# Four GNN layers in one kernel: the own rows of stages B and D move from VectorE to ScalarE

## The chip, the cores and the metric

One core of one Trainium2 chip runs the whole program in one launch. The metric is the device time of one execution in microseconds (us); the median of three timed runs is given. A profiled execution of the same program is the source of every row below. The engines are TensorE (PE, matmuls and transposes), VectorE (DVE), ScalarE (ACT), GpSimd (POOL, which here issues every indirect gather and scatter) and SyncE (SP, which issues the plain DMAs). Each engine runs its own instructions in order and waits on semaphores that others raise.

## What is computed

A node table x of 100000 x 64 and 25000 edges (src, dst, sorted by dst) go through four graph layers, each with a layer norm in front and a residual behind it:

```python
h = maximum(layernorm(x), 0);  x = x + L0(h, edge_attr, src, dst)   # attention over edges, segment softmax
h = maximum(layernorm(x), 0);  x = x + L1(h, src, dst)              # degree-normed sum, linear, + h
h = maximum(layernorm(x), 0);  x = x + L2(h, edge_index)            # two GCN convs with self loops, + h
h = maximum(layernorm(x), 0);  x = x + L3(h, edge_index)            # two GCN convs, relu(. + h)
# gcn_conv: xw = x @ W;  out[d] = sum over edges s->d of dis[s]*dis[d]*xw[s], plus the self loop;  + b
```

Every conv sums rows of source nodes into destination rows. A self loop adds the node's own row, scaled.

## The kernel before

**Two streams of work share the engines.** One works on the slots of edges ("mn_" names): 196 tiles of 128 slots x 64 features, 25 groups (`GROUPS`, n) of 8 tiles (the last of 4), so a group is a tile of 128 x 512. It goes through six stages A to F, each a pass over all 25 groups: A ends the attention layer, B is L1, C and D are the two convs of L2, E and F those of L3. The other works on the nodes ("node_" names) in units of 512 columns that need no slot (L2 and L3 on them are local), in steps called ticks. A tick does one step of up to six units at once. `node_ticks` says which tick stands in which iteration of the slot loop: in B and D 0.72 ticks for each group, so most iterations (here: one group number of one stage) hold a tick, and about two in seven hold none. The last groups of a stage hold none either (`QUIET`). Units below 25 (`LOCALS`) are rows that later stages gather; their ticks also copy four kinds of rows out (`local_copy` on ScalarE, L1343; `keep_local` on SyncE, L1153). These ticks fill stage A and the first ten iterations of B.

**One group of B or D.** GpSimd gathers 8 tiles of source rows into one of four ring buffers (`mn_ring`, L529); it runs ahead until the ring is full. VectorE scales them (B, L1561) or adds the group's own rows to them (D, L1566, out of `keep`). TensorE transposes (L1918), VectorE sums along the segments with a scan (L1581, `mn_total`), TensorE multiplies with the weights (product: L1928 and L1929 in B, L1933 in D), ScalarE evicts (`mix`, L2019 or L2021), TensorE transposes back (L1949). One iteration later VectorE adds the residual (L1634) and centers (L1602, L1604), ScalarE squares (L2004), VectorE reduces (L1648), ScalarE makes 1/std (L2009, L2012) and VectorE normalises into `mn_h` (L1658).

**Own rows.** The next stage gathers from a table that holds this stage's rows, and adds each node's own row. So `normalise` ends in B and D with a multiplication of h by the factor of each row, `f2m`, into the group's part of `keep` (L1662, one VectorE instruction of 128 x 512), which raises the semaphore `row`. SyncE waits for `row` in `store` and writes `keep` to the table (L1806); at the end of a stage GpSimd's first gather of the next waits for all these stores. In C and E the own rows are made on ScalarE instead, by `own_rows` (L2030): eight activations of 128 x 64, each with its column of `f2m` as the scale, read from PSUM (`bank[7]`).

**What orders the work.** The order on each engine is that of the code. VectorE in an iteration of B or D, group g: scan(g), finish(g-1) (residual, centering), gather_sum(g+1), variance(g-1), normalise(g-1), and then the tick's own operations. ScalarE: begin(t) (L1320, L1305), squares(g-1), mix(g), deviation(g-1), then the rest of the tick, which ends with L1378, L1326 twice and, in ticks of local units, copies L1343. SyncE: keep_local of the tick, the small operands of the next group, store(g-1) (own rows, the residual L1814, in D also h, L1817), the residual of the next group (`mn_rin`, L1795), then the tick's loads and writes (L1145, L1161). GpSimd: gathers alone, then the final scatter.

Of the kernel before, what the change touches and what calls it, by code (L numbers as in the profile page):

```python
# [11 lines left out]
ACT = mybir.ActivationFunctionType  # L12
# [5 lines left out]
F = 64  # L18
# [1441 lines left out]
def main_phase(K):  # L1460

    nc, A, C, D, bank = K["nc"], K["A"], K["C"], K["D"], K["bank"]
    R = 4
    with Phase(nc) as ctx:
# [7 lines left out]
        total, h = sb("total", 2), sb("h", 2)  # L1472
# [17 lines left out]
        def tiles(g):  # L1490
            return 2 * pairs_of(g)
# [24 lines left out]
        def at(st, g):  # L1516
            return STAGES.index(st) * n + g
# [24 lines left out]
        def h_uses(i, k):  # L1542

            return sum(1 for j in range(i) if j % 2 == k and order[j][0] in "AD")

        with nc.Block() as block:
            @block.vector
            def _(v):
                def gather_sum(st, g):

                    i = at(st, g)
                    k = i % R
                    w = w_of(g)
                    here = ring[:, k, 0:w]
                    if st == "A":
                        v.wait_ge(s["fcol_in"][i % 2], 32 * fcol_uses(i))
                        v.tensor_tensor(here, of_group(keep, g), fcol[:, i % 2, 0:w], ALU.mult).then_inc(s["gs"], 1)
                        return
                    v.wait_ge(s["fetched"][k], gathers(i))
                    if st == "B":  # L1560
                        v.tensor_tensor(rows3(ring[:, k, :], g), rows3(ring[:, k, :], g), scale(C["osc"], g), ALU.mult) \  # L1561
                            .then_inc(s["gs"], 1)
                    else:
                        if st in "DF":
                            v.wait_ge(s["row"], i - 2 * n + 1)
                        v.tensor_tensor(here, here, of_group(keep, g), ALU.add).then_inc(s["gs"], 1)  # L1566

                def scan(st, g):
# [82 lines left out]
                def normalise(st, g):  # L1651
                    i = norm_at(st, g)
                    w = w_of(g)
                    v.wait_ge(s["rstd"], i + 1)
                    if st == "D" or st == "A" and g >= 2:
                        v.wait_ge(s["h_kept"][at(st, g) % 2], 16 * h_uses(at(st, g), at(st, g) % 2))
                    hb = h[:, at(st, g) % 2, :]
                    v.scalar_tensor_tensor(rows3(hb, g), rows3(cent[:, i % 2, :], g), 0.0, wide(rstd[:, i % 2, :], g),  # L1658
                                           ALU.max, ALU.mult).then_inc(s["h"], 1)
                    v.wait_ge(s["h"], i + 1)  # L1660
                    if st in "BD":
                        v.tensor_tensor(group3(keep, g), rows3(hb, g), scale(C["f2m"], g), ALU.mult) \  # L1662
                            .then_inc(s["row"], 1)
                    if st != "D":
                        v.tensor_tensor(x[:, i % 3, 0:w], x[:, i % 3, 0:w], hb[:, 0:w], ALU.add).then_inc(s["res"], 1)
# [331 lines left out]
            @block.scalar  # L1997
            def _(act):
                act.preload_act_table_set("natural_log_exp_and_others")
                begin, rest = node_scalar(K, nd, act)  # L2000

                def squares(i, g):
                    act.wait_ge(s["cent"], i + 1)
                    act.activation(square[:, 0, 0:w_of(g)], cent[:, i % 2, 0:w_of(g)], ACT.Square) \  # L2004
                        .then_inc(s["squared"], 1)

                def deviation(i, g):
                    act.wait_ge(s["var"], i + 1)
                    act.activation(lnv[:, 0, 0:tiles(g)], var[:, 0, 0:tiles(g)], ACT.Ln, bias=C["eps"][:, 0:1],  # L2009
                                   scale=1.0 / F).then_inc(s["lnv"], 1)  # L2010
                    act.wait_ge(s["lnv"], i + 1)
                    act.activation(rstd[:, i % 2, 0:tiles(g)], lnv[:, 0, 0:tiles(g)], ACT.Exp, scale=-0.5) \  # L2012
                        .then_inc(s["rstd"], 1)

                def mix(i, st, g):
                    act.wait_ge(s["product"], i - n + 1)
                    w, layer = w_of(g), "CDEF".find(st)
                    if st == "B":
                        act.activation(mixed[:, 0, 0:w], bank[6][:, 0:w], ACT.Copy).then_inc(s["mixed"], 1)  # L2019
                    else:  # L2020
                        act.activation(mixed[:, 0, 0:w], bank[6][:, 0:w], ACT.Relu if st in "CE" else ACT.Identity,  # L2021
                                       bias=C["bias"][:, layer:layer + 1]).then_inc(s["mixed"], 1)

                def own_rows(st, g):
                    i = at(st, g)
                    act.wait_ge(s["back"], i + 1)
                    act.wait_ge(s["gs"], i + 1)
                    for j in range(tiles(g)):
                        t = 2 * GP * g + j
                        last = act.activation(keep[:, t * F:t * F + F], bank[7][:, j * F:j * F + F], ACT.Copy,  # L2030
                                              scale=C["f2m"][:, t:t + 1])
                    last.then_inc(s["row"], 1)

                for i, (st, g) in enumerate(order):
                    if st == "A" and g > 0:
                        squares(norm_at(st, g - 1), g - 1)
                    if st in "CE" and g > 0:
                        own_rows(st, g - 1)
                    if g < n - 1:
                        for t in ticks[i][:1]:  # L2040
                            begin(t)
                    if st in "BD" and g > 0:
                        squares(norm_at(st, g - 1), g - 1)
                    inside = st in INSIDE and g < n - 1 and len(ticks[i]) > 0
                    if st in "BD" and not inside:
                        mix(i, st, g)
                    if st in NORMS and g > 0:
                        deviation(norm_at(st, g - 1), g - 1)
                    if st in "CEF" and not inside:
                        mix(i, st, g)  # L2050
                    if st in "CE" and g == n - 1:
                        own_rows(st, g)
                    if st in NORMS and g == n - 1:
                        squares(norm_at(st, g), g)
                        deviation(norm_at(st, g), g)
                    for t in ticks[i]:
                        if g == n - 1 or t > ticks[i][0]:
                            begin(t)
                        rest(t, partial(mix, i, st, g) if inside and t == ticks[i][0] else None)


# [23 lines left out]
```

## Time and profile before

| | us |
|---|---|
| median of three runs (2444.17 to 2448.79) | 2447.31 |
| the profiled execution | 2450.44 |
| its span, first to last instruction | 2448.7 |
| stage B, first scan to the first gather of C | 847 to 1111 |
| stage C | 1111 to 1378 |
| stage D | 1378 to 1661 |
| stage E | 1661 to 1929 |
| stage F, with the scatter behind it | 1929 to 2449 |

The stages are read from the gathers: the first one of a stage can't start before the last row of the stage before it is stored. Ahead of B lie the preparation and stage A. The four slices at the end of the profile, some 245 us, hold only GpSimd's scatter of the result. No engine is busy for more than 75% of the span (VectorE 1846.2 us, TensorE 1785.8, GpSimd 1781.5, ScalarE 1376.5), so each stage must be read for itself.

### The profile page before, as it was taken

How to read it: one execution, taken by the hardware profiler on the slowest of the kernel's cores; microseconds unless marked ns; L12 is line 12 of the kernel's file. 1: busy time of each engine (PE TensorE's matmuls, PEld its weight loads, DVE VectorE, ACT ScalarE, POOL GpSimd, SP SyncE). 2: the span in 40 equal slices, each digit the busy share in tenths (PEclk: the TensorE clock that was granted, in tenths of full speed). 3: DMA queues.
4: the chain of work that ended last, by engine and by line, in shares of the span. 5: the costliest groups of instructions: out<-in, count | busy, mean ns of one | idle time of the engine just before them, and what ended most of it. 6: DMA issues, size and time to landing. Idle time of an engine off the chain costs nothing.

```text
span 2448.7 us, 26381 instructions
## 1 busy us (share of the span) xinstructions
PE 1785.8 (73%) x6414; PEld 873.7 (36%) x6414; DVE 1846.2 (75%) x3016; ACT 1376.5 (56%) x3086; POOL 1781.5 (73%) x1776
## 2 busy tenths in 40 slices
PE   3888888864998588878999878778999788860000
PEld 1433333322444243433444334433444344430000
DVE  6999998746888478986999688886999799960000
ACT  2766767632887365546888655546888666620000
POOL 6777777776777777736777577756777577777776
PEclk9999999985999799978999888988999899975555
DMA  2344443225776354433444356553444455440000
GB/s 71 90 124 133 124 122 96 71 75 131 229 242 215 117 172 133 137 115 105 129 127 128 107 167 185 178 179 110 128 129 128 117 133 142 122 139 23 22 22 20
DMA packets 223229, 302.24 MB, mean 123 GB/s; under 512 B 78896, under 2 KB 85165, under 8 KB 222952
## 3 DMA queue, kind: packets, MB, share of 16 engines
q1 hardware_dynamic: 166632, 249.64, 30.8%
q0 software_dynamic: 56448, 50.92, 11.4%
q8 instruction: 56, 0.92, 0.2%
q14 instruction: 93, 0.76, 0.1%
HBM read 156.13 MB, written 144.91 MB: 123 GB/s over the span
## 4 chain that ended last, share of the span: by engine, by line
DVE 22%; POOL 21%; issue 14%; PE 11%; ACT 6%; DMA 2%; DVEq 0%; POOLq 0%; SPq 0%; ACTq 0%
POOL mn_ring L529 13%; POOL out_dram L1889 8%; PE bank L1197 5%; DVE node_h L1407 5%; DVE mn_total L1581 4%; DVE node_x L1431 2%; DVE node_h L1452 1%; DVE mn_ring L1566 1%; ACT node_square L1326 1%; PE bank L1191 1%; DVE node_mean L1414 1%; ACT node_std L1310 1%; PE bank L1206 1%; PE bank L1201 1%; DVE mn_scaled L1597 1%
## 5 line engine op out<-in xcount | busy, mean ns | idle before, releaser
L529 POOL DMA_INDIRECT mn_ring<-slot_rows,addr_i x980 | 975.7, 996 | 395.0 <-issue 294.4
L1197 PE MATMUL bank<-node_x,center 128*128 128x512 f32 x492 | 251.6, 626 | 96.8 <-DVE node_h L1407 93.4
L1326 ACT ACTIVATE node_square<-bank 128x512 f32<-128x512 f32 x246 | 145.8, 593 | 224.0 <-PE bank L1197 224.0
L1206 PE MATMUL bank<-node_h,wconv 128*128 128x512 f32 x492 | 266.2, 624 | 0.3 <-DVE mn_sums L1719 0.3
L529 POOL DMA_INDIRECT found<-node_table,look_i x196 | 210.9, 1076 | 75.2 <-issue 63.1
L1201 PE MATMUL bank<-node_square,mean 128*128 128x512 f32 x492 | 262.0, 615 | 2.9 <-ACT node_std L1305 2.2
L529 POOL DMA_INDIRECT xin<-in_x_dram,src_i x192 | 196.0, 1021 | 64.4 <-issue 57.9
L529 POOL DMA_INDIRECT xin<-in_x_dram,dst_i x192 | 196.0, 1021 | 58.5 <-issue 58.5
L1889 POOL DMA_INDIRECT out_dram<-keep,scat_i x196 | 192.7, 983 | 62.4 <-issue 62.4
L1211 PE MATMUL bank<-node_act,wconv 128*128 128x512 f32 x442 | 230.2, 603 | 3.5 <-ACT node_act L1320 3.5
L1320 ACT ACTIVATE node_act<-bank,bias 128x512 f32<-128x512 f32 x246 | 170.2, 692 | 89.7 <-PE bank L1206 89.7
L1407 DVE SCALAR_TENSOR_TENSOR node_h<-bank,node_std 128x512 f32<-128x512 f32 x246 | 168.2, 684 | 54.6 <-ACT node_std L1310 52.8
L1305 ACT ACTIVATE node_std<-bank,eps 128x512 f32<-128x512 f32 x246 | 171.9, 699 | 21.0 <-PE bank L1201 20.6
L1581 DVE TENSOR_TENSOR_SCAN mn_total<-same,mn_total,bank 128x512 f32<-128x512 uint8 x120 | 150.1, 1251 | 26.9 <-PE bank L1918 26.9
L1197 PEld LDWEIGHTS bank<-node_x,center 128*128 128x128 f32 x492 | 83.6, 195 | 211.9 <-DVE node_x L1431 152.4
L719 PE MATMUL bank<-fr_s_lo,fr_s_hi 128*128 128x392 f16 x392 | 138.4, 353 | 27.7 <-ACT fr_d_h L800 18.9
L1310 ACT ACTIVATE node_std<-node_std 128x512 f32<-128x512 f32 x246 | 154.8, 629 | 5.3
L1201 PEld LDWEIGHTS bank<-node_square,mean 128*128 128x128 f32 x492 | 95.3, 198 | 135.9 <-issue 121.1
L800 ACT ACTIVATE fr_d_h<-fr_d_far,w 128x128 f16<-128x128 f16 x392 | 135.9, 394 | 6.4
L721 PE MATMUL bank<-fr_d_lo,fr_d_h 128*128 128x392 f16 x392 | 137.7, 351 | 0.0
L1933 PE MATMUL bank<-mn_scaled,wconv 128*128 128x512 f32 (+1 forms) x200 | 115.4, 661 | 29.9 <-DVE mn_scaled L1597 29.9
L723 PE MATMUL bank<-fr_d_lo,fr_d_h 128*128 128x392 f16 x392 | 136.9, 349 | 0.0
(337 smaller groups left out, 3809.8 us busy)
## 6 DMA issues: line engine op xcount, KB each, us to landing
out_dram<-node_rows SPq DMA_DIRECT2D x98, 256.0 KB
mn_rin<-res SPq DMA_DIRECT2D x96, 256.0 KB, 3.7
slot_rows<-node_rows SPq DMA_DIRECT2D x96, 256.0 KB
slot_rows<-keep SPq DMA_DIRECT2D x96, 256.0 KB
mn_fcol<-f_rows SPq DMA_DIRECT2D x192, 128.0 KB
res<-mn_x SPq DMA_DIRECT2D x72, 256.0 KB, 3.1
node_x_in<-in_x_dram SPq DMA_DIRECT2D x64, 256.0 KB, 2.9
mn_ring<-slot_rows,addr_i POOLq DMA_INDIRECT x980
```

The lines of the kernel that those rows point to most:

```text
L529: return eng.indirect_dma_start(out=dest, out_offset=None, in_=table, in_offset=bass.IndirectOffsetOnAxis(ap=index, axis=0))
L1197: pe.matmul(bank[i][:, :], C["center"][:, :], src, start=True, stop=True).then_inc(s["centered"][i], 1)
L1201: pe.matmul(bank[4][:, :], C["mean"][:, :], nd.square[:, i - 1, :], start=True, stop=True) \
L1206: pe.matmul(bank[5 if i == 2 else 1][:, :], C["wconv"][:, 2 * i - 4, :], nd.h[i][:, u % 2, :], start=True, stop=True) \
L1211: pe.matmul(bank[5 if i == 2 else 1][:, :], C["wconv"][:, 2 * i - 3, :], nd.act[i][:, 0, :], start=True, stop=True) \
L1305: act.activation(nd.std[:, i - 2, :], bank[4][:, :], ACT.Ln, bias=C["eps"][:, 0:1]) \
L1310: act.activation(nd.std[:, i - 2, :], nd.std[:, i - 2, :], ACT.Exp, scale=-0.5).then_inc(s["rstd"][i], 1)
L1320: act.activation(nd.act[i][:, 0, :], bank[5 if i == 2 else 1][:, :], ACT.Relu, bias=C["bias"][:, 2 * i - 4:2 * i - 3]) \
L1326: act.activation(nd.square[:, i - 1, :], bank[i][:, :], ACT.Square).then_inc(s["squared"][i], 1)
L1407: v.scalar_tensor_tensor(h, bank[i][:, :], 0.0, nd.std[:, i - 2, :], ALU.max, ALU.mult).then_inc(s["h"][i], 1)
L1581: v.tensor_tensor_scan(total[:, i % 2, 0:w], of_group(C["same"], g), source, 0.0 if g == 0 else total[:, 1 - i % 2, W - 1:W], ALU.mult, AL ...
L1889: gp.indirect_dma_start(out=K["out"], out_offset=bass.IndirectOffsetOnAxis(ap=C["scat"][:, t:t + 1], axis=0), in_=keep[:, t * F:t * F + F] ...
```

## The change

In B and D the multiplication into `keep` leaves VectorE for all groups up to g = 22 (`normalise` keeps it for the last two). ScalarE's `own_rows` takes it over: it now reads h, waits for `h`, and is called at the end of the iteration, behind all of the tick's activations, for group g-1. `normalise` gets a wait on `row` from its third group on, since h has two buffers that ScalarE now reads later, and `gather_sum` waits for `row` in all stages.

```diff
--- before.py
+++ after.py
@@ -1561,8 +1561,7 @@
                         v.tensor_tensor(rows3(ring[:, k, :], g), rows3(ring[:, k, :], g), scale(C["osc"], g), ALU.mult) \
                             .then_inc(s["gs"], 1)
                     else:
-                        if st in "DF":
-                            v.wait_ge(s["row"], i - 2 * n + 1)
+                        v.wait_ge(s["row"], i - 2 * n + 1)
                         v.tensor_tensor(here, here, of_group(keep, g), ALU.add).then_inc(s["gs"], 1)
 
                 def scan(st, g):
@@ -1654,11 +1653,13 @@
                     v.wait_ge(s["rstd"], i + 1)
                     if st == "D" or st == "A" and g >= 2:
                         v.wait_ge(s["h_kept"][at(st, g) % 2], 16 * h_uses(at(st, g), at(st, g) % 2))
+                    if st in "BD" and g >= 2:
+                        v.wait_ge(s["row"], at(st, g) - n - 1)
                     hb = h[:, at(st, g) % 2, :]
                     v.scalar_tensor_tensor(rows3(hb, g), rows3(cent[:, i % 2, :], g), 0.0, wide(rstd[:, i % 2, :], g),
                                            ALU.max, ALU.mult).then_inc(s["h"], 1)
                     v.wait_ge(s["h"], i + 1)
-                    if st in "BD":
+                    if st in "BD" and g >= n - 2:
                         v.tensor_tensor(group3(keep, g), rows3(hb, g), scale(C["f2m"], g), ALU.mult) \
                             .then_inc(s["row"], 1)
                     if st != "D":
@@ -2023,11 +2024,15 @@
 
                 def own_rows(st, g):
                     i = at(st, g)
-                    act.wait_ge(s["back"], i + 1)
+                    if st in "CE":
+                        act.wait_ge(s["back"], i + 1)
+                    else:
+                        act.wait_ge(s["h"], norm_at(st, g) + 1)
                     act.wait_ge(s["gs"], i + 1)
+                    source = bank[7] if st in "CE" else h[:, i % 2, :]
                     for j in range(tiles(g)):
                         t = 2 * GP * g + j
-                        last = act.activation(keep[:, t * F:t * F + F], bank[7][:, j * F:j * F + F], ACT.Copy,
+                        last = act.activation(keep[:, t * F:t * F + F], source[:, j * F:j * F + F], ACT.Copy,
                                               scale=C["f2m"][:, t:t + 1])
                     last.then_inc(s["row"], 1)
 
@@ -2057,6 +2062,8 @@
                         if g == n - 1 or t > ticks[i][0]:
                             begin(t)
                         rest(t, partial(mix, i, st, g) if inside and t == ticks[i][0] else None)
+                    if st in "BD" and 0 < g < n - 1:
+                        own_rows(st, g - 1)
 
 
 # ---- launch: one core; inputs and outputs as the reference has them ----
```

VectorE in stage B, an early iteration without a tick, before (the names in brackets behind "waits" are semaphores, `fr_u_x2` is one whose number was used under that name earlier):

```order
L1561 TENSOR_TENSOR mn_ring<-mn_ring,osc 128x512 [waits fr_u_x2]
L1648 TENSOR_REDUCE mn_var<-mn_square 128x8 [waits mn_squared]
L1658 SCALAR_TENSOR_TENSOR mn_h<-mn_cent,mn_rstd 128x512 [waits mn_rstd]
L1662 TENSOR_TENSOR keep<-mn_h,f2m 128x512 [waits mn_h]
L1665 TENSOR_TENSOR mn_x<-mn_x,mn_h 128x512
L1581 SCALAR_TENSOR_TENSOR mn_total<-same,mn_total,bank 128x512 [waits mn_total,mn_back,mn_turned]
```

And in the changed kernel at the same place:

```order
L1561 TENSOR_TENSOR mn_ring<-mn_ring,osc 128x512 [waits fr_u_x2]
L1647 TENSOR_REDUCE mn_var<-mn_square 128x8 [waits mn_squared]
L1659 SCALAR_TENSOR_TENSOR mn_h<-mn_cent,mn_rstd 128x512 [waits mn_row,mn_rstd]
L1666 TENSOR_TENSOR mn_x<-mn_x,mn_h 128x512 [waits mn_h]
L1580 SCALAR_TENSOR_TENSOR mn_total<-same,mn_total,bank 128x512 [waits mn_total,mn_back,mn_turned]
```

The row into `keep` is gone, the addition behind it (`res`) takes over the wait for h, and the normalisation waits for `row` as well.

ScalarE in stage B, a late iteration, from the end of one tick into the next one, before (numbers behind names are buffers; `node_act2` and `node_std` belong to the next tick's begin, `mn_` rows to the slots):

```order
L1378 ACTIVATE node_x2<-bank0 128x512
L1326 ACTIVATE node_square<-bank3 128x512
L1326 ACTIVATE node_square<-bank2 128x512
L1320 ACTIVATE node_act2<-bank5,bias 128x512
L1305 ACTIVATE node_std<-bank4,eps 128x512
L2004 ACTIVATE mn_square<-mn_cent 128x512
L2019 ACTIVATE mn_mixed<-bank6 128x512
L2009 ACTIVATE mn_lnv<-mn_var,eps 128x8
```

And in the changed kernel at the same place:

```order
L1378 ACTIVATE node_x2<-bank0 128x512
L1326 ACTIVATE node_square<-bank3 128x512
L1326 ACTIVATE node_square<-bank2 128x512
L2035 ACTIVATE keep<-mn_h,f2m 128x64 x8
L1320 ACTIVATE node_act2<-bank5,bias 128x512
L1305 ACTIVATE node_std<-bank4,eps 128x512
L2005 ACTIVATE mn_square<-mn_cent 128x512
L2020 ACTIVATE mn_mixed<-bank6 128x512
```

Eight pieces stand between the last square of a tick and the first activation of the next. On TensorE, GpSimd and SyncE the order of instructions is the same as before.

## Rows read from the trace of the kernel before

**Rows 1.** Chain that ended last, shares by line, within stage B, then stage D.

```profile
by line: issue 11.8%; DVE mn_total L1581 8.3%; DVE node_h L1407 7.1%; DVE mn_h L1658 6.3%; DVE mn_x L1665 5.9%; PE bank L1929 4.8%; PE bank L1928 4.4%; DVE mn_x L1634 4.2%; DVE mn_cent L1604 4.2%; DVE mn_mean L1602 4.2%; DVE mn_var L1648 3.
...
by line: POOL mn_ring L529 60.8%; issue 20.5%; DMA mn_ring<-slot_rows,addr_i 3.5%; DVE mn_total L1581 1.8%; DVE mn_var L1648 1.3%; PE bank L1211 1.3%; DMA slot_rows<-keep 1.1%; PE bank L1933 1.1%; DVE mn_h L1658 0.9%; DVE mn_cent L1604 0.9%
```

**Rows 2.** GpSimd's gathers of C, then D: count, busy, mean ns, idle before.

```profile
L529 POOL DMA_INDIRECT mn_ring<-slot_rows,addr_i x196 | 192.1, 980 | 98.2 <-issue 59.4 <-DMA slot_rows<-keep 38.8
...
L529 POOL DMA_INDIRECT mn_ring<-slot_rows,addr_i x196 | 201.1, 1026 | 75.0 <-issue 59.1 <-DMA slot_rows<-keep 15.6 <-PE bank L1918 0.3
```

**Rows 3.** VectorE in one late tick iteration of B: start, duration, operation.

```profile
984.36 1.27 DVE L1581 TENSOR_TENSOR_SCAN mn_total<-same,mn_total,bank 128x512 f32<-128x512 uint8 x1
...
990.37 0.69 DVE L1658 SCALAR_TENSOR_TENSOR mn_h<-mn_cent,mn_rstd 128x512 f32<-128x512 f32 x1 [0.61 <-ACT mn_rstd L2012]
991.10 0.69 DVE L1662 TENSOR_TENSOR keep<-mn_h,f2m 128x512 f32<-128x512 f32 x1
991.71 0.69 DVE L1665 TENSOR_TENSOR mn_x<-mn_x,mn_h 128x512 f32<-128x512 f32 x1
...
996.29 1.27 DVE L1581 TENSOR_TENSOR_SCAN mn_total<-same,mn_total,bank 128x512 f32<-128x512 uint8 x1
```

**Rows 4.** ScalarE in the same iteration and the next; idle before, releaser in brackets.

```profile
985.19 0.60 ACT L1326 ACTIVATE node_square<-bank 128x512 f32<-128x512 f32 x1 [0.26 <-PE bank L1197]
...
988.42 0.63 ACT L2004 ACTIVATE mn_square<-mn_cent 128x512 f32<-128x512 f32 x1 [0.66 <-DVE mn_cent L1604]
...
997.12 0.60 ACT L1326 ACTIVATE node_square<-bank 128x512 f32<-128x512 f32 x1 [0.26 <-PE bank L1197]
1000.35 0.63 ACT L2004 ACTIVATE mn_square<-mn_cent 128x512 f32<-128x512 f32 x1 [2.63 <-DVE mn_cent L1604]
```

**Rows 5.** ScalarE in stage C, the 64-column pieces and what stands around them.

```profile
1162.65 0.58 ACT L1326 ACTIVATE node_square<-bank 128x512 f32<-128x512 f32 x1
1163.46 1.74 ACT L2030 ACTIVATE keep<-bank,f2m 128x64 f32<-128x64 f32 x8 [0.22 <-PE bank L1949]
1165.04 0.74 ACT L1320 ACTIVATE node_act<-bank,bias 128x512 f32<-128x512 f32 x1
1165.61 0.75 ACT L1305 ACTIVATE node_std<-bank,eps 128x512 f32<-128x512 f32 x1
```

**Rows 6.** GpSimd in D: gathers beside VectorE's multiplication, first, a long one, last.

```profile
1412.11 0.94 POOL L529 DMA_INDIRECT mn_ring<-slot_rows,addr_i  x1 [0.30 <-issue]
...
1618.50 1.30 POOL L529 DMA_INDIRECT mn_ring<-slot_rows,addr_i  x1 [0.30 <-issue]
...
1629.41 1.07 POOL L529 DMA_INDIRECT mn_ring<-slot_rows,addr_i  x1 [0.30 <-issue]
```

**Rows 7.** VectorE's multiplications while D's gathers run: count, busy, mean ns, idle before.

```profile
L1662 DVE TENSOR_TENSOR keep<-mn_h,f2m 128x512 f32<-128x512 f32 x21 | 14.5, 692 | 0.7
```

**Rows 8.** GpSimd: the first and the last gather of D, the first of E.

```profile
1377.87 0.94 POOL L529 DMA_INDIRECT mn_ring<-slot_rows,addr_i  x1 [15.56 <-DMA slot_rows<-keep]
...
1637.10 1.32 POOL L529 DMA_INDIRECT mn_ring<-slot_rows,addr_i  x1 [0.30 <-issue]
1661.06 1.19 POOL L529 DMA_INDIRECT mn_ring<-slot_rows,addr_i  x1 [22.64 <-DMA slot_rows<-keep]
```

**Rows 9.** Waits in D: who waited for whom, us in total, times, longest.

```profile
DVE mn_ring L1566 <- DMA mn_ring<-slot_rows,addr_i: 16.3, 10, 3.2
```

**Rows 10.** SyncE's queue in an early tick iteration of B: start, issue time.

```profile
860.96 0.32 SPq L1806 DMA_DIRECT2D slot_rows<-keep  x1
...
863.23 4.94 SPq L1153 DMA_DIRECT2D slot_rows<-node_rows  x4
```

**Rows 11.** ScalarE in early B: a tick's last copy, the next tick's first.

```profile
867.23 0.60 ACT L1343 ACTIVATE node_rows<-bank 128x512 f32<-128x512 f32 x1
...
872.23 0.58 ACT L1343 ACTIVATE node_rows<-bank 128x512 f32<-128x512 f32 x1
```

**Rows 12.** Chain of the end of A: landing of a store of local rows.

```profile
828.06 2.06 DMA slot_rows<-node_rows
```

## The prediction

> **What bounds the kernel now.** I read the stages one by one, since no engine is busy for more than 75% of the span. First the chain of work that ended last, cut to stages B and D [rows 1]. In B its shares are spread over a loop of VectorE, TensorE and ScalarE (scan, product, h, x, centering), with VectorE's lines in front and no GpSimd line among the large ones: B waits for computing. In D 60.8% of the chain are gathers and another 20.5% the "issue" gaps between them: D waits for GpSimd. The reader should see that the same edit meets two different limits.
>
> That D is GpSimd's can be seen twice more. From its first gather at 1377.87 to the end of its last at 1638.42 us [rows 8] GpSimd has 196 gathers and nearly no idle but the 0.30 us in front of each (59.1 us; the 15.6 us is the wait ahead of the first) [rows 2]. And VectorE waits for a landing gather ten times, 16.3 us in total [rows 9]. A faster VectorE alone would only wait more there.
>
> **VectorE in B: what is removed.** In a late tick iteration h starts at 990.37, the multiplication at 991.10, the addition behind it at 991.71 [rows 3]. The first step of 0.73 us holds the wait for h, the second of 0.61 us is one instruction's pace. Without the multiplication the addition inherits the wait, so 0.61 us goes per group. Twenty-three groups (g = 0 to 22) lose it: 14.0 us is the most that B can give. In D no addition follows, and the next instruction doesn't need h, so there 0.73 us goes.
>
> **ScalarE in B: what is added.** Stage C shows the pieces: eight from 1163.46, and the next activation at 1165.04, so they hold the engine for 1.58 us [rows 5]. There they read PSUM, here SBUF; One starts 0.20 us behind the other and lasts some 0.34 us (1.74 less seven steps). I take the same pace, with 2.7 us, eight pieces without overlap, as the far end. The Trainium skill, "ScalarE: Activation LUTs", section "What ACT_TABLE_LOAD costs", speaks against small pieces: a fixed 186 ns, 93 ns more for a pointer operand, and some 93 ns of overlap; as an estimate from it eight pieces of 64 columns take 1.9 us, and by that each late tick iteration would gain about 0.25 us instead of 0.5 and the sum would be 2 us smaller. The trace's 1.58 us decides.
>
> Where do they lie? Behind the tick's last square, ScalarE today waits: from the square at 985.19 to the square of the slots at 988.42 pass 3.23 us, which end with a wait of 0.66 us for VectorE's centering [rows 4]. With the pieces this becomes about 0.5 (square to next start) + 1.58 + twice 0.57 (the steps of L1320 and L1305 when nothing holds them, 1165.04 to 1165.61 [rows 5]) = 3.22 us. So the slack is used up almost exactly: the path over ScalarE gets no longer, and the loop from square to square (985.19 to 997.12, 11.93 us [rows 4]; the scans say the same, 984.36 to 996.29 [rows 3]) still loses VectorE's 0.61 us between h and the addition. I book 0.5, since the pieces may be a little slower from SBUF (0.33 if they take 1.85 us). In an iteration without a tick ScalarE waits 2.63 us before its next square [rows 4], and the pieces hide whole: 0.61 us.
>
> By the table of ticks, late B has 14 of the 23 iterations (g = 10 to 23): eight with a tick, six without. 8 x 0.5 + 6 x 0.61 = 7.7 us gained; the ends are 5.7 and 8.5.
>
> **SyncE's queue in early B.** The first nine iterations have ticks of local units, and here a moved wait costs. `store` waits for `row`; so far VectorE raised it in the middle of the iteration, now ScalarE raises it behind the whole tick. Behind that wait stand in SyncE's queue the residual's store and load, the tick's load, and then the next tick's stores of local rows, whose buffers ScalarE needs free for its next copies. One iteration: the tick's last copy starts at 867.23 [rows 11]; plus 0.48 to the next start and 1.58, the rows are ready at 869.3. From that store to the first local store SyncE needs 2.27 us (860.96 to 863.23 [rows 10]), and a store of local rows lands in 2.06 us [rows 12]: 873.6. ScalarE's first copy of the next tick starts at 872.23 now [rows 11]. It would wait 1.4 us, and 1/std of the node stream, VectorE and the transposes stand behind it; less the 0.61 us, such an iteration loses 0.8. This takes two iterations with ticks in a row: three of the nine. The other six gain some 0.4 (ScalarE is fuller here). 3 x 0.8 - 6 x 0.4 = 0. The ends: a gain of 5.5 us if the queue never holds anybody, and a loss of 6 if the wait is half as long again and spreads to the neighbours.
>
> B: -7.7 us. GpSimd doesn't stop that: the chain of B holds no gather among its large lines [rows 1].
>
> **D.** VectorE's 0.73 us doesn't count while GpSimd sets the pace; but the multiplication itself slows GpSimd. A gather takes 0.94 us undisturbed [rows 8]; 24 gathers of D run beside one of the 21 multiplications [rows 7], the first at 1412.11, the last at 1629.41, some as long as 1.30 [rows 6]. Over the 24, the time above 0.94 us sums to 5.3 us (summed from the stage's timelines of both engines). All of D's 196 are 196 x (1.026 - 0.94) = 16.9 us above, C's 7.8 [rows 2], so 5.3 fits in. I take 4.5, as some gathers will slide under other such operations; the ends are 0 and 5.3. The Trainium skill, "SBUF — State Buffer", section "SBUF: two separate sides", has a port pair that VectorE and GpSimd share as an exclusive lock, where the loser fully blocks, and ScalarE outside of it. The trace agrees that there is a collision, but at 0.22 us for each gather beside one, not at VectorE's 0.69.
>
> Behind the last gather (1638.42 to 1661.06 [rows 8]) three multiplications go (2.2 us at most), but SyncE's small operand for the last groups is now queued behind a store that waits for ScalarE, up to 1.8 us late. I book -0.5. D: -5.0.
>
> **Nothing else.** A, C, E, F keep their instructions; they start earlier. The new wait of `normalise` is for rows two groups back, made an iteration earlier. The wait in `gather_sum` is for rows of the stage before.
>
> **Sum.** 7.7 + 0 + 4.5 + 0.5 = 12.7 us off the profiled execution of 2450.44, 2437.7. The median stands 3.1 lower, so 2434.6. The ends: all gains, 8.5 + 5.5 + 5.3 + 2.2 = 21.5, 2425.8; all losses, -5.7 + 6 + 0 + 1.8 = 2.1 slower, 2449.4.
>
> **The rivals.**
> 1. D keeps its pace: the stretched gathers only meet other VectorE operations. For it: the additions and the scaling of D stretch gathers too. Against: there is one such operation less per group. 7.7 + 0.5 = 8.2 off: 2439.
> 2. SyncE's queue never holds ScalarE in early B. For it: part of the 2.27 us is the load's own wait for TensorE, which will be over by then. Against: the landing alone is 2 us. All nine iterations gain 0.5: 12.7 + 4.5 = 17.2 off, 2430.
> 3. The gain of B is lost in that queue: every early tick iteration waits like the three, 7 x 1.1 - 2 x 0.6 = 6.5, and D gives 2: 7.7 - 6.5 + 2 = 3.2 off, 2444.
> 4. Slower: ScalarE becomes the bound. If the pieces take over 2.2 us (0.27 each), the path square to square grows by more than the 0.61 that VectorE gives. At 2.7 us late tick iterations lose 0.5 (8 x 0.5), early ones 1.5 (7 x 1.5), the eight without tick gain 0.6 each, D stands: 4.0 + 10.5 - 4.8 = 9.7 slower, 2457. Against: C's pieces [rows 5].
> 5. A gather beside a multiplication really waits for all of it, and the 0.22 us is only what overlapped: 21 x 0.69 = 14.5 in D, 22.7 off with the rest, 2424.6. This is what the full lock of the Trainium skill's page would do. Against: the 16.9 us are all that D has, for some 90 operations of that kind.
>
> **How the numbers follow.** Forecast 32%, rivals 20, 20, 15, 8 and 5%. A measurement of this kernel can tell about 0.2%, 4.9 us, from no change: below 2442.4 is faster, above 2452.2 slower. The forecast and rivals 1, 2 and 5 lie below, 77%, of which I give 7 to the middle for their spread; rival 3 lies in the middle, rival 4 above, with 2% for delays of which no row tells, taken from the middle. Faster 0.70, same 0.20, slower 0.10. The range runs from 2425 (the good ends) to 2448 (rival 3 and most of the bad ends); rival 4 and half of rival 5 are out.
>
> **What would show it.** Late B: scans 11.4 us apart instead of 11.93, and 0.6 us closer without a tick. Eight pieces in 1.6 to 1.85 us. Early B: L1343 waiting for a DMA about three times, 1 to 2 us each. D: gathers with a mean near 1003 ns, VectorE waiting more than 16.3 us for them. C and E as long as before. I am wrong if the late scans stay 11.9 apart (ScalarE or TensorE took over), if D's mean stays at 1026, or if C, E or F change by more than 2 us.

## The result and the profile after

The changed kernel takes 2462.84 us (median of nine runs, 2457.55 to 2466.38), the kernel before in the same comparison 2445.16: a ratio of 1.0071, 95% interval 1.0059 to 1.0082. It is slower by 0.7%, where 2434.6 was predicted. The profiled execution took 2461.01 us. That is 10.6 us above the one before, of the 17.7 us between the medians: the profiled execution before lies 5.3 us above its median, the one after 1.8 below.

The page of the changed kernel begins with its span and the busy time of the engines:

```profile
span 2459.2 us, 26830 instructions
...
PE 1793.6 (73%) x6414; PEld 873.1 (36%) x6414; DVE 1820.8 (74%) x2970; ACT 1461.4 (59%) x3454; POOL 1779.5 (72%) x1776
```

VectorE lost 25 us of work (1846.2 before), ScalarE gained 85 (1376.5 before), and the span grew. So the stages must be read apart. The boundaries are starts of VectorE's scans (stage B, groups 1, 10 and 24) and of GpSimd's gathers, as in [rows 8]; all columns are us.

| | up to B's first scan | early B, scan 1 to 10 | late B, scan 10 to 24 | B's end, to C's first gather | C | D's gathers | D's end, to E's first gather | E | rest |
|---|---|---|---|---|---|---|---|---|---|
| before | 847.4 | 99.8 | 144.2 | 14.0 | 267.1 | 260.6 | 22.6 | 267.8 | 519.8 |
| after | 845.3 | 113.7 | 137.6 | 14.1 | 265.0 | 260.6 | 28.4 | 267.5 | 521.4 |
| difference | -2.1 | +13.9 | -6.6 | 0 | -2.1 | 0 | +5.7 | -0.3 | +1.5 |

Late B gained, early B and D's end lost, D's gathers stood. The columns in which the instructions are the same as before move by up to 2.1 us here, so a single number of that size says nothing. The columns add up to some 10 of the 10.6 us between the profiled executions; the other 7 us between the medians are not placed by them.

**Late B.** VectorE and then ScalarE in a late tick iteration (start, duration; idle before and its releaser in brackets). This answers to [rows 3] and [rows 4].

```profile
994.98 1.27 DVE L1580 TENSOR_TENSOR_SCAN mn_total<-same,mn_total,bank 128x512 f32<-128x512 uint8 x1
...
1001.30 0.69 DVE L1659 SCALAR_TENSOR_TENSOR mn_h<-mn_cent,mn_rstd 128x512 f32<-128x512 f32 x1 [0.61 <-ACT mn_rstd L2013]
1002.03 0.69 DVE L1666 TENSOR_TENSOR mn_x<-mn_x,mn_h 128x512 f32<-128x512 f32 x1
...
1006.62 1.27 DVE L1580 TENSOR_TENSOR_SCAN mn_total<-same,mn_total,bank 128x512 f32<-128x512 uint8 x1
```

```profile
995.81 0.60 ACT L1326 ACTIVATE node_square<-bank 128x512 f32<-128x512 f32 x1 [0.26 <-PE bank L1197]
996.30 2.01 ACT L2035 ACTIVATE keep<-mn_h,f2m 128x64 f32<-128x64 f32 x8
998.21 0.67 ACT L1320 ACTIVATE node_act<-bank,bias 128x512 f32<-128x512 f32 x1
998.78 0.67 ACT L1305 ACTIVATE node_std<-bank,eps 128x512 f32<-128x512 f32 x1
999.35 0.62 ACT L2005 ACTIVATE mn_square<-mn_cent 128x512 f32<-128x512 f32 x1
...
1007.45 0.60 ACT L1326 ACTIVATE node_square<-bank 128x512 f32<-128x512 f32 x1 [0.26 <-PE bank L1197]
```

The addition follows h by 0.73 us, with no multiplication between. The scans are 11.64 us apart, as are the squares (11.93 before). The eight pieces hold ScalarE for 1.91 us (996.30 to 998.21), and the slots' square comes 3.54 us behind the node square at 995.81, 0.3 later than the 3.23 of before: the slack was a little too small for the pieces. Without a tick the scans are 7.36 us apart (964.65 to 972.01; 7.95 before).

**Early B.** The five longest steps in the chain of work that ended last, from 845 to 966 us, are all landings of stores of local rows:

```profile
870.17 4.16 DMA slot_rows<-node_rows
890.86 4.16 DMA slot_rows<-node_rows
906.62 4.92 DMA slot_rows<-node_rows
925.14 3.90 DMA slot_rows<-node_rows
943.67 5.60 DMA slot_rows<-node_rows
```

SyncE's queue at the first of them, and ScalarE around it:

```profile
868.35 0.32 SPq L1807 DMA_DIRECT2D slot_rows<-keep  x1
868.71 0.43 SPq L1815 DMA_DIRECT2D res<-mn_x  x1
869.24 0.39 SPq L1796 DMA_DIRECT2D mn_rin<-res  x1
869.68 0.45 SPq L1145 DMA_DIRECT2D node_x_in<-node_rows  x1
870.17 2.51 SPq L1153 DMA_DIRECT2D slot_rows<-node_rows  x4
```

```profile
865.82 0.60 ACT L1343 ACTIVATE node_rows<-bank 128x512 f32<-128x512 f32 x1
866.32 2.00 ACT L2035 ACTIVATE keep<-mn_h,f2m 128x64 f32<-128x64 f32 x8
868.23 0.67 ACT L1320 ACTIVATE node_act<-bank,bias 128x512 f32<-128x512 f32 x1
...
871.07 0.21 ACT L2013 ACTIVATE mn_rstd<-mn_lnv 128x8 f32<-128x8 f32 x1
874.41 0.60 ACT L1343 ACTIVATE node_rows<-bank 128x512 f32<-128x512 f32 x1 [3.13 <-DMA slot_rows<-node_rows]
```

The rows' store starts at 868.35, right behind the last piece. The residual's store and load, the tick's load and the four local stores follow in one burst, and the first local store lands 4.16 us after its issue. ScalarE has had nothing to do since 871.07 and waits 3.13 us until 874.41. Over early B (who waits for whom, us in total, times, longest):

```profile
ACT node_rows L1343 <- DMA slot_rows<-node_rows: 11.1, 5, 3.9
```

**D.** The gathers of D, as in [rows 2], and two of the waits, the second of them that of [rows 9]:

```profile
L529 POOL DMA_INDIRECT mn_ring<-slot_rows,addr_i x196 | 201.2, 1027 | 73.4 <-issue 59.1 <-DMA slot_rows<-keep 14.0 <-PE bank L1919 0.3
```

```profile
DVE mn_scaled L1596 <- DMA mn_fcol<-f_rows: 25.4, 7, 4.5
...
DVE mn_ring L1565 <- DMA mn_ring<-slot_rows,addr_i: 5.6, 4, 2.3
```

A gather takes 1027 ns in the mean, 1026 before. VectorE waits less for gathers (5.6 us, 16.3 before), since it now waits 25.4 us for the small operand `mn_fcol`, which SyncE's queue brings in two transfers of 128 KB. At one such place, and at the last two of the seven, VectorE; then SyncE at the first place:

```profile
1473.34 1.28 DVE L1580 TENSOR_TENSOR_SCAN mn_total<-same,mn_total,bank 128x512 f32<-128x512 uint8 x1
1478.15 0.74 DVE L1596 TENSOR_TENSOR mn_scaled<-mn_total,mn_fcol 128x512 f32<-128x512 f32 x1 [3.53 <-DMA mn_fcol<-f_rows]
...
1630.52 0.69 DVE L1596 TENSOR_TENSOR mn_scaled<-mn_total,mn_fcol 128x512 f32<-128x512 f32 x1 [4.06 <-DMA mn_fcol<-f_rows]
...
1652.09 0.69 DVE L1596 TENSOR_TENSOR mn_scaled<-mn_total,mn_fcol 128x512 f32<-128x512 f32 x1 [3.12 <-DMA mn_fcol<-f_rows]
```

```profile
1469.93 0.33 SPq L1807 DMA_DIRECT2D slot_rows<-keep  x1
...
1473.06 1.11 SPq L1770 DMA_DIRECT2D mn_fcol<-f_rows  x2
```

The operand is issued 3.1 us behind the store that waited, and lands where VectorE has been idle for 3.53 us. As long as GpSimd sets D's pace such a wait only takes the place of a wait for gathers. The last two come when few gathers are left, and then none: the last one ends at 1641.96. The chain from there (start, duration):

```profile
1642.61 2.01 ACT keep L2035 x8
1644.64 0.33 SPq L1807
...
1647.61 0.45 SPq L1770
1648.11 3.90 DMA mn_fcol<-f_rows
...
1652.70 0.69 DVE mn_x L1633
...
1668.36 1.70 DMA slot_rows<-keep
...
1670.33 1.18 POOL mn_ring L529
```

Pieces, store, five transfers more, the operand at 1647.61, whose second transfer takes 3.90 us to land (the step that starts at 1648.11), and then VectorE's work for the last groups; E's first gather stands at the end.

### The profile page after: what moved, and what is told of

Read it like the earlier page. It is cut to its first block, busy times and chain, and to the rows that moved or that the text cites. A ratio compares the mean times of both kernels' runs of the same rounds, so it can differ in the third digit from the quotient of the medians.

```text
span 2459.2 us, 26830 instructions
## 1 busy us (share of the span) xinstructions
PE 1793.6 (73%) x6414; PEld 873.1 (36%) x6414; DVE 1820.8 (74%) x2970; ACT 1461.4 (59%) x3454; POOL 1779.5 (72%) x1776
## 4 chain that ended last, share of the span: by engine, by line
DVE 17%; POOL 16%; PE 15%; issue 13%; ACT 9%; DMA 4%; SPq 1%; DVEq 0%; POOLq 0%; ACTq 0%
POOL mn_ring L529 8%; POOL out_dram L1890 8%; PE bank L1197 7%; DVE node_h L1407 4%; DVE mn_total L1580 3%; ACT keep L2035 2%; PE bank L1191 2%; PE bank L1206 1%; DVE node_x L1431 1%; DMA mn_fcol<-f_rows 1%; PE bank L1201 1%; DVE mn_ring L1565 1%; DVE node_h L1452 1%; ACT node_std L1310 1%; ACT node_std L1305 1%
## 5 line engine op out<-in xcount | busy, mean ns | idle before, releaser
L719 PE MATMUL bank<-fr_s_lo,fr_s_hi 128*128 128x392 f16 x392 | 138.6, 353 | 28.4 <-ACT fr_d_h L800 18.8
L721 PE MATMUL bank<-fr_d_lo,fr_d_h 128*128 128x392 f16 x392 | 137.7, 351 | 0.0
```

## The experiments

Theory 1: the time is lost in SyncE's queue, since all that stands behind the rows' store now starts when ScalarE is through, and early B's local stores and D's small operand are what is missed. Theory 2: it is lost to the pieces themselves, which fill ScalarE. For D: either the multiplication's collision with the gathers is real and its gain is hidden behind the waits for `mn_fcol`, or gathers meet other operations in its place. Each run was compared with the kernel before on the same chip.

**e1_store_last.** In the changed kernel the rows' store leaves its place and goes behind the next group's operands, one iteration later; the rest of `store` waits for `h` alone.

```diff
+                    elif st in "BD" and g < n - 2:
+                        sp.wait_ge(s["h"], norm_at(st, g) + 1)
                     elif st != "F":
...
                         fill_kv(*order[i + 1])
+                    if st in "BD" and g > 1:
+                        store_rows(*order[i - 2])
```

> The changed kernel, with one move in SyncE's queue: the store of a group's own rows in B and D is issued one iteration later, behind the next operands, so that nothing stands behind its wait on ScalarE. Queue theory (the changed kernel loses because the residuals, loads, local rows and small operands wait behind that store and then land in one burst): the 11.1 us in which ScalarE waits for local stores and the 25.4 us in which VectorE waits for mn_fcol go nearly to 0, early B falls from 113.7 us (scan 1 to 10) to 95 to 99, D's end from 28 to some 22 us, and the whole is 8 to 16 us faster than the kernel before. Rival (the pieces themselves on ScalarE slow the loop): the time stays within 4 us of the changed kernel.

2437.67 us against 2445.71, 0.9972 [0.9960, 0.9983]; early B 98.4, late B 137.7, D's gathers 260.3, D's end 22.2. The gain of 8.0 us is at the lower edge of what I had expected. The pieces are all still there, behind the tick; with the queue alone changed both losses are gone. This goes against theory 2. D's gathers don't fall, although no `mn_fcol` stands among the waits there any more; what VectorE waits for now is gathers (waits in D):

```profile
DVE mn_ring L1565 <- DMA mn_ring<-slot_rows,addr_i: 32.3, 14, 7.2
```

**e2_pieces_only.** The kernel before, and ScalarE makes the pieces as well, into a tile that nobody reads; `normalise` waits for them, SyncE doesn't.

```diff
+                    if st in "BD" and g >= 2:
+                        v.wait_ge(s["own"], "BD".index(st) * (n - 2) + g - 1)
...
+                    if st in "BD" and 0 < g < n - 1:
+                        pieces(st, g - 1)
```

> The kernel before, to which ScalarE's eight pieces are added at the changed kernel's place, into a spare tile that nobody stores; VectorE keeps its multiplication and SyncE waits as before. Queue theory: +0 to +6 us, since the pieces of 1.9 us lie in slack in late B and D and cost a few tenths in early B. Rival (the pieces themselves): +18 us or more, since nothing is taken from VectorE either.

2452.64 us against 2445.71, 1.0024 [1.0012, 1.0036], so about 6 or 7 us slower, early B 105.5, late B 145.7. This lies at the upper edge of what I had expected: ScalarE's time is not free in early B.

**e3_queue_only.** The kernel before, and SyncE's store also waits for an activation of a single column at the end of ScalarE's iteration.

```diff
                         sp.wait_ge(s["row"], at(st, g) - n + 1)
+                        if st in "BD" and g < n - 2:
+                            sp.wait_ge(s["own"], "BD".index(st) * (n - 2) + g + 1)
```

> The kernel before, where VectorE multiplies as ever and ScalarE has no pieces, but SyncE's store of the own rows waits for a tiny activation (128x1) that ScalarE issues at the end of the iteration, where the changed kernel has its pieces. Queue theory: slower by 15 to 30 us, with waits for local stores in early B and for mn_fcol in D like those of the changed kernel. Rival (the pieces themselves): within 4 us of the kernel before.

2452.32 us against 2445.71, 1.0032 [1.0019, 1.0046]; early B 103.5, D's end 24.3. The wait of the copies is there, but short:

```profile
ACT node_rows L1343 <- DMA slot_rows<-node_rows: 5.3, 3, 1.9
```

At 6.6 us the queue alone costs less than half of the least that I had expected from theory 1. Neither half explains the loss by itself.

**e5_queue_and_pieces.** Both edits together: VectorE still multiplies, ScalarE makes the pieces into the spare tile, and the store waits for them (the diffs of e2 and e3).

> e2 and e3 joined: ScalarE's eight pieces at the changed kernel's place (into a spare tile), and SyncE's store of the own rows waits for the last of them, while VectorE still multiplies into keep. In early B the pieces alone cost 5.7 us and the queue alone 3.7. If the two simply add, early B (scan 1 to 10) is 109 us and no wait for mn_fcol stands in D. If they multiply (the pieces put off the store by another 1.9 us, past the point at which the landing comes too late), early B is 115 to 120 us, D has 15 to 25 us of waits for mn_fcol, and the whole is 20 to 30 us slower than the kernel before.

2481.53 us against 2447.55, 1.0140 [1.0117, 1.0163]. Early B is 120.7, 20.9 us longer than before, where the halves alone cost 5.7 and 3.7; D's end is 36.0. The copies wait as in the changed kernel, and in D VectorE stands idle ahead of L1598, the operation that reads `mn_fcol`, as often and almost as long as there:

```profile
ACT node_rows L1343 <- DMA slot_rows<-node_rows: 12.4, 3, 5.2
...
DVE mn_scaled L1598 <- issue: 23.7, 7, 4.0
```

The view names no releaser for the second row ("issue"). The semaphore records do: each of the seven waits ends 0.08 us behind the last update of an `mn_fcol` transfer, as each of the seven in the changed kernel does. e3 has such waits too, 7.6 us in six places. So the halves act together, in both stages, and more strongly than expected (34 us in all, from two runs). That the pieces put the waiting store later by their own length, on top of the wait for the tick's end, is how I read it; no run varies that delay by itself.

**e4_tiny_mult.** What VectorE can give, with nothing added anywhere: the kernel before, with the multiplication on 8 columns instead of 512 for g up to 22 (the other columns of these own rows are left out).

```diff
-                        v.tensor_tensor(group3(keep, g), rows3(hb, g), scale(C["f2m"], g), ALU.mult) \
+                        v.tensor_tensor(group3(keep, g) if full else keep[:, o:o + 8], ...
```

> The kernel before, where the multiplication into keep covers only 8 columns of each group up to g = 22 of B and D (the rest of the own rows is left out, so these rows are wrong), in its old place with its old semaphores. It shows what VectorE's time alone is worth. My theory: B 10 to 13 us shorter (23 x 0.5), and D as long as before, since its gathers set the pace and their mean stayed at 1027 ns when the multiplication left: 10 to 14 us faster in all. Rival (the prediction's step on the gathers): their mean in D falls to about 1003 ns and D is 4 to 5 us shorter as well: 15 to 18 us faster.

2434.85 us, 0.9961 [0.9946, 0.9976], 10.9 us faster. Early B 96.0, late B 136.8, D's end 20.9; D's gathers 260.7, with the mean in this row:

```profile
L529 POOL DMA_INDIRECT mn_ring<-slot_rows,addr_i x196 | 201.1, 1026 | 80.3 <-issue 58.5 <-DMA slot_rows<-keep 20.9 <-PE bank L1921 0.9
```

The multiplication is down to 0.17 us, no wait for a late operand is listed that could hide anything, and D's gathers take 1026 ns as before. So the gain of 4.5 us isn't hidden here; it isn't there.

**e8_quiet_d.** Does VectorE slow D's gathers at all? e4, and in D the ring addition and the scaling behind the scan work on 8 columns too, so three operations with two inputs for each group are gone.

```diff
+                        c = 8 if st == "D" else w
+                        v.tensor_tensor(here[:, 0:c], here[:, 0:c], keep[:, g * W:g * W + c], ALU.add).then_inc(s["gs"], 1)
...
+                        c = 8 if st == "D" and g > 0 else w
```

> The kernel of e4 (multiplication into keep cut to 8 columns in B and D), and in D also the addition of the own rows into the ring and the scaling of the scan cut to 8 columns of each group (what they leave out makes the rows of D and behind it wrong). Three of VectorE's four operations with two inputs in SBUF are then nearly gone from D. If these stretch the gathers, their mean in D falls from 1026 ns to under 970 and the stage's gathers end after 250 us or less instead of 260.5. If the pace of the gathers is set by something else, the mean stays above 1015 ns and the length within 3 us.

2425.26 us against 2447.55, 0.9910 [0.9890, 0.9929]. D's gathers take 250.8 us, 9.8 less than before, and their mean falls:

```profile
L529 POOL DMA_INDIRECT mn_ring<-slot_rows,addr_i x196 | 191.3, 976 | 80.0 <-issue 59.1 <-DMA slot_rows<-keep 20.6 <-PE bank L1923 0.3
```

Both numbers lie just outside of what I had expected (under 970 ns, 250 us or less), but clear of no change: 196 x 0.050 = 9.8 us, so VectorE does slow the gathers. The ring addition and the scaling were not cut one by one, so what each of them gives isn't shown.

**e6_pieces_in_gap.** The changed kernel, with the pieces not behind the tick but ahead of its two last squares (behind L1378), where ScalarE waits for TensorE; in iterations without a tick they stay at the end.

```diff
             act.activation(nd.x2[:, u % 2, :], bank[0][:, :], ACT.Copy).then_inc(s["x2"], 1)
+        if gap:
+            gap()
         if 0 <= t - 3 < n:
             squares(3, t - 3)
```

> The changed kernel with the eight pieces moved forward on ScalarE, into its wait ahead of the tick's two squares; SyncE's queue as in the changed kernel. The store is then released some 3.5 us earlier. Queue theory: ScalarE's waits for local stores fall from 11.1 us to under 5, those for mn_fcol from 25.4 to under 8, early B to 98 to 104 us, D's end to 22 to 24 us, the whole 2433 to 2442 us. Rival (the place of the pieces doesn't matter, or TensorE's turn behind them suffers): over 2450 us.

2436.36 us against 2447.55, 0.9953 [0.9937, 0.9969]; early B 96.7, late B 135.8, D's end 22.3. SyncE's order is that of the changed kernel and the pieces are as many; only their place differs. The two waits, in early B and in D:

```profile
ACT node_rows L1343 <- DMA slot_rows<-node_rows: 1.1, 2, 0.9
...
DVE mn_scaled L1598 <- DMA mn_fcol<-f_rows: 3.4, 5, 1.2
```

11.1 us became 1.1, and 25.4 became 3.4. D's gathers take 257.9 us here, 2.6 less than before, the shortest of all versions that keep the other two operations; e7, with the pieces at the same place, has 259.8.

**e7_gap_store_last.** e6 and e1 together.

> e6 and e1 joined: pieces in ScalarE's gap and the rows' store behind the rest of SyncE's queue. If what e1 still lacks against e4 (early B 98.4 against 96.0, D's end 22.2 against 20.9) is the pieces' place at the tick's end, this comes to 2433 to 2437 us, up to 4 us below e1. If the gap is no better a place, it stays at e1's 2437 to 2441.

2437.81 us, 0.9961 [0.9949, 0.9974]. The intervals of e1, e6 and e7 overlap: with the rows ready early, moving the store gives nothing more that could be told apart.

**e9_fcol_first.** The changed kernel; in D alone the small operands are issued one iteration earlier, ahead of the store that waits.

```diff
+                    elif st == "D" and g < n - 1:
+                        if g == 0:
+                            fill_kv(*order[i + 1])
+                        if g < n - 2:
+                            fill_kv(*order[i + 2])
```

> The changed kernel; in D only, SyncE issues the small operand of the iteration after the next (mn_fcol) ahead of the store that waits for ScalarE instead of behind it. Queue theory: VectorE's 25.4 us of waits for mn_fcol go to 0 to 2, D's end falls from 28.4 to 22 to 23 us, early B stays at 113 to 114 us, and the whole is 4 to 8 us below the changed kernel. Rival (D's end grew for another reason, as the pieces or the residuals): D's end stays above 27 us.

2457.18 us against 2445.42, 1.0043 [1.0027, 1.0059]. D's end 23.4 (28.4 in the changed kernel), early B still 112.9. No wait for `mn_fcol` is left. The residual, which stands in the queue behind the same store, takes a part of its place:

```profile
DVE mn_x L1633 <- DMA mn_rin<-res: 4.2, 5, 2.5
```

**e10_locals_first.** The changed kernel; in B alone the local stores of the next tick are issued ahead of the store that waits.

```diff
-                    if g < n - 1:
+                    if g < n - 1 and not (st == "B" and g > 0):
...
+                    if st == "B" and g < n - 2:
+                        for t in ticks[i + 1]:
+                            keep_local(t)
```

> The changed kernel; in B only, SyncE issues the next tick's stores of local rows ahead of the store that waits for ScalarE instead of at the start of the next iteration. Queue theory: ScalarE's 11.1 us of waits for local stores go to under 3, early B falls from 113.7 to 100 to 106 us (the pieces' own 5.7 us less VectorE's gain remain), D's end stays at 28 us, and the whole is 7 to 13 us below the changed kernel. Rival: early B stays above 110 us, since the residuals and loads behind the store are what is late.

2449.00 us, 1.0014 [1.0002, 1.0025]. Early B 100.6 (113.7 in the changed kernel), and the copies wait for no local store any more; D's end still 29.8, with its wait:

```profile
DVE mn_scaled L1596 <- DMA mn_fcol<-f_rows: 25.9, 7, 5.2
```

e9 and e10 take the two losses apart. Against the kernel before of its own comparison the changed kernel is 17.7 us slower, e9 11.8 and e10 3.6: 5.9 us belong to D's end and 14.1 to early B. Together that is 20.0 us, more than the 17.7 that were lost, as it has to be beside what late B gains. e1, which moves the store itself, takes 25.7 us off; no run places the difference of 5.7, and it is about what the intervals leave open.

Three versions that leave nothing out beat both kernels. e6 has the lowest median, 0.47% below the kernel before [0.31, 0.63], about what e4 has without any piece (0.39%).

## Why the prediction was wrong, step by step

| step | predicted, us | in the profiles, us |
|---|---|---|
| late B | -7.7 | -6.6 |
| early B | 0 (-5.5 to +6) | +13.9 |
| D's gathers | -4.5 (-5.3 to 0) | 0 |
| D's end | -0.5 (-2.2 to +1.8) | +5.7 |
| all else | 0 | -3.0 |
| sum | -12.7 | +10.6 (with 0.6 of rounding, between B's first two scans, and around the span) |

**Late B: right, its size within its ends.** Scans 11.4 us apart were forecast, 11.64 came in the iteration shown, and 7.36 without a tick where 0.6 less than 7.95 was forecast. The eight iterations with a tick are not alike: the three behind an iteration without one came out 11.33 to 11.53 apart, the five behind another tick 11.64, so there ScalarE's pieces took back half of what VectorE gave. e6, with the pieces in the gap, has 11.33 or 11.34 in all eight and gains 8.4 us in late B; e2, where the pieces stand behind the tick and VectorE gives nothing, has 12.24 for 11.93 in the same five. So the gain that is missing from the forecast was lost to the pieces' place and length.

**The pieces: mis-sized.** "I take the same pace" as in C, 1.58 us, was the wrong choice; from h in SBUF eight pieces take 1.91 us. The activations of both forms in the changed kernel (count, shortest/median/longest in ns, first and last start):

```profile
L2035 ACT ACTIVATE keep<-bank,f2m x392: 306/325/362, 1146.8 to 1935.2; 128x64 f32<-128x64 f32 x196
L2035 ACT ACTIVATE keep<-mn_h,f2m x368: 331/336/349, 866.3 to 1659.2; 128x64 f32<-128x64 f32 x184
```

One is only 11 ns longer, but one starts 0.24 us behind the other (1.91/8) instead of 0.20. Their source is what differs: PSUM in C and E, SBUF in B and D. The estimate worked out from the Trainium skill, "ScalarE: Activation LUTs", section "What ACT_TABLE_LOAD costs", was 1.9 us, and this trace agrees with it at 1.91; the trace of stage C, which I let decide, had the pieces on another source. By that estimate late B would have come out at about -5.7, 0.9 us from what was measured.

**Early B: the term that decided.** The mechanism stood in the prediction ("here a moved wait costs"), with the right queue, the right waiting line and the right order. Its size was off. For the iteration that I worked out, times count from the start of the tick's last copy (867.23 before, 865.82 after). The rows were ready 2.50 us behind it instead of 2.06, as the pieces are longer; the queue needed 1.82 us to the first local store, less than my 2.27; and the next copy, for which I had the buffer free after 6.4 us, started after 8.6. What failed is the landing: 4.16 us, and 3.90 to 5.60 in the five of the chain, where I took 2.06 from [rows 12]. That row is the first store of its burst at the end of A, while here it lands behind four others of 256 KB each; that the burst is what makes it longer was not tested by itself. A row of the kernel before would have warned: of the DMA issues of the stretch that is early B (KB each, median us from issue to landing) the residual's load, as large and in the same burst.

```profile
mn_rin<-res SPq DMA_DIRECT2D x8, 256.0 KB, 3.8
```

So ScalarE waited five times, 0.8 to 3.9 us each and 11.1 in all, not three times 1.4. And the cost isn't the sum of its parts (e2, e3, e5): I had added a loss and a gain for each iteration as if each stood for itself.

**D's gathers: a wrong step.** That "there is one such operation less per group" did not make the gathers shorter. The 196 gathers of D lie 16.9 us above 0.94 us each before, and 17.0 in the changed kernel and in e4. Gathers that overlap the ring addition are 0.16 us above in the mean before and 0.25 after, those that overlap the centering 0.14 and 0.23. This is what rival 1 said: the stretch goes to other operations. Why it does is not settled by any run. The 5.3 us were summed over the gathers beside the multiplication, and a gather often runs beside several operations: in e4 20 gathers still overlap the 0.17 us that are left of it and lie 3.1 us above in sum, so such a count doesn't show whose doing the stretch is. Over all profiles the term is small: the mean gather of D takes 1021 to 1030 ns in the four with the multiplication (before, e2, e3, e5) and 1013 to 1027 in the seven without it (the changed kernel, e1, e4, e6, e7, e9, e10), on average 3.6 ns less, 0.7 us for the 196, where 4.5 was booked.

Rival 5 priced 21 multiplications at 0.69 us each, 14.5 us in D; e4 gave none of it, and three operations of each group gave 9.8 us (e8). The full lock of the Trainium skill's "SBUF — State Buffer", section "SBUF: two separate sides", stood beside that rival; the traces here agree that there is a collision (e8), but not that every multiplication costs the gathers its own length (e4).

**D's end: mis-sized.** I had "up to 1.8 us late" for the small operand behind the store; VectorE waited up to 4.5 us for it, and 3.12 us behind the last gather. The 1.8 us was the pieces' delay alone; the burst between the store and the operand (1644.64 to 1647.61) and its landing of 3.90 us, with two transfers of 128 KB, were left out.

**The chances.** The only slower case had ScalarE as the bound, and early B's queue had no price above +6 us. Rival 3 named the cause with a loss of 1.1 us for each of seven iterations with a tick; at its real size it would have been the slower case. Of the signs of being wrong, D's mean at 1026 came true (1027). C moved by 2.1 us, just over the 2 that was named, but over all twelve profiles it takes 265.0 to 267.1 us with the same instructions, so this one tells nothing.

## What to carry to other kernels

A store that gets a later producer carries with it everything behind it in its in-order queue: list those transfers, find who needs each one next, and price their landing from rows of the same stretch with the same burst, not from a lone transfer elsewhere. When an engine takes over work, put it into the gap where that engine already waits, as e6 does, rather than at the end of its turn; there the same instructions gained 0.5% instead of losing 0.7%. Removing one of several operations that collide with another engine can give nothing, so try on the chip with all of them gone and with one gone before booking a gain; that a gather is longer beside an operation doesn't show that it would be shorter without it.

## What was unexpected

The delays in early B are not additive: 5.7 us for the pieces alone and 3.7 us for the later store alone became 20.9 us together in early B (e2, e3, e5). And GpSimd's gathers kept their total stretch, 16.9 to 17.0 us, whether VectorE's multiplication was there or not (before, after, e4); it lies between 14.2 and 17.6 us in all profiles but e8, and at 7.1 there, with three operations of each group cut. What moves the stretch from one operation to the next stays open.
